# A two-layer language tower: one padded embedding table, weight quantisation moved to the embedding stage, and a reordered token loop

## The edit

Three things are done. The host lays the three tables into one of 50,259 rows of 384 floats: a token's values in the columns of its table, a 1.0 in the bias column of its table, zeros elsewhere; one indirect DMA a tile fetches finished rows straight into one of eight `cat` buffers, and the masks go. The weights of the feed-forward layer are loaded, quantised (VectorE, two instructions a tile over tiles 0 to 14) and transposed (one turn a tile from tile 18) inside the embedding stage, and the stage `quantise_weights` goes; the embedding's loops are written out. In the token loop the gate scores come first and signal SiLU by themselves, the input row is quantised three tiles ahead, its transpose stands between gate and up, and the down-projection is that of the tile before.

```diff
-def embed(nc, ids, tables, weights, biases, resid, stats, ident, tag):
+def embed(nc, ids, table, weights, biases, resid, stats, ident, ffn_weights, tag):
...
-        rows = [sb(f"rows{s}", [128, sum(EMB_DIMS)], F32) for s in range(N)]
-        cat = [sb(f"cat{s}", [128, 384], F32) for s in range(2)]
+        cat = [sb(f"cat{s}", [128, CAT_WIDTH], F32) for s in range(N)]
...
+        TURN_FROM = 18
+
+        def quant_steps_after(t):
+
+            return range(min(2 * t, FSTEPS), min(2 * t + 2, FSTEPS))
+
+        def turns_after(t):
+
+            return [t - TURN_FROM] if 0 <= t - TURN_FROM < len(fturns) else []
...
         @block.sync
         def _(sp):
...
+            for n, (w, _, tiles, _) in enumerate(jobs):
+                full = w.shape[0] // 128
+                sp.dma_start(frows[n][:, 0:full, :], w[0:full * 128, :].rearrange("(t p) d -> p t d", p=128)
+                             ).then_inc(frow_in[n], 16)
...
         @block.vector
         def _(dve):
             dve.wait_ge(ids_in, 16)
             chain = Chain(dve, prep)
             chain.step(nc.vector.tensor_copy(ids_f[:], ids_i[:]))
-            for k in range(3):
-                lo, hi = CUTOFFS[k], CUTOFFS[k + 1]
...
+            chain.step(nc.vector.tensor_scalar(index_f[:], ids_f[:], 1.0, 0.0, ALU.add, ALU.max))
+            chain.step(nc.vector.tensor_scalar(index[:], index_f[:], float(CUTOFFS[-1] + 1), None, ALU.min))
...
+            def quant_step(at):
+                n, k = at // Fp4.STEPS, at % Fp4.STEPS
+                _, _, tiles, width = jobs[n]
+                if k == 0:
+                    dve.wait_ge(frow_in[n], 32 if n < 2 else 16)
+                if at:
+                    dve.wait_ge(fsteps, at)
+                quant.step(k, frows[n][:].rearrange("p t d -> p (t d)"), tiles * width).then_inc(fsteps, 1)
+
+            for t in range(TILES):
+                for at in quant_steps_after(t):
+                    quant_step(at)
+                dve.wait_ge(stored, t + 1)
                 row_stats(nc, resid, stats, t).then_inc(measured, 1)
...
         @block.gpsimd
         def _(pool):
             pool.wait_ge(prep, PREP)
-            with pool.Fori(0, TILES // N) as i:
-                for g in range(N // GROUP):
-                    first = i * N + g * GROUP
...
+            for t in range(TILES):
+                if t >= N:
+                    pool.wait_ge(turned, t - N + 1)
+                nc.gpsimd.indirect_dma_start(cat[t % N][:], None, table, bass.IndirectOffsetOnAxis(
+                    ap=index[:, t:t + 1], axis=0)).then_inc(gathered[t % N], 16)
...
         @block.tensor
         def _(pe):
...
+            turn_cat(0)
             pe.wait_ge(w_in, 16 * (HALVES + 5))
-            every_tile(pe, step)
+            for t in range(TILES):
+                if t < TILES - 1:
+                    turn_cat(t + 1)
+                project(t)
+                for at in turns_after(t):
+                    turn_weights(at)
...
-def quantise_weights(nc, ident, w_up, w_gate, w_down, up_t, gate_t, down_t, tag):
...
 def fp4_mlp(nc, resid, mean, rstd, ident, up_t, gate_t, down_t, out, tag):
...
             def step(b, after):
                 for k in range(HS):
                     hstep(b, k)
-                    if after == 2:
-                        xstep(b.ahead(2), k)
-                    if k == FINISH_AT and not b.first:
-                        finish(b.ahead(-1))
+                    if after == 3:
+                        xstep(b.ahead(3), k)
+                    if k == FINISH_AT and two_before(b):
+                        finish(b.ahead(-2))
...
+            def gate(b):
                 pe.wait_ge(xcopied, b.n + 1)
                 if not b.first:
                     pe.wait_ge(hsteps, (b.n - 1) * HS + 1)
-                for ps, w in ((ps_g, gate_t), (ps_u, up_t)):
...
-                m.then_inc(scored, 1)
+                score(b, ps_g, gate_t).then_inc(gated, 1)
+
+            def up(b):
+                score(b, ps_u, up_t).then_inc(scored, 1)
...
             def step(b, after):
                 if after:
-                    score(b.ahead(1))
+                    gate(b.ahead(1))
+                if after >= 2:
+                    turn_x(b.ahead(2))
+                if after:
+                    up(b.ahead(1))
                 turn_h(b)
-                if after == 2:
-                    turn_x(b.ahead(2))
-                down(b)
+                if not b.first:
+                    down(b.ahead(-1))
...
             def silu(b):
-                act.wait_ge(scored, b.n + 1)
+                act.wait_ge(gated, b.n + 1)
+                if not b.first:
+                    act.wait_ge(hsteps, (b.n - 1) * HS + 1)
                 nc.scalar.activation(act_g[b.slot][:], ps_g[:, :, 0:HW], ACT.Silu).then_inc(silu_done, 1)
...
             def step(b, after):
                 if after:
                     silu(b.ahead(1))
+                if after >= 2:
+                    copy_x(b.ahead(2))
                 copy_h(b)
-                if after == 2:
-                    copy_x(b.ahead(2))
...
-def ffn_layer(nc, resid, stats, ident, a, out, tag):
+def ffn_layer(nc, resid, stats, ident, up_t, gate_t, down_t, out, tag):
...
         norm_stats(nc, stats, mean, rstd, tag + "n")
-        quantise_weights(nc, ident, a["w_up"], a["w_gate"], a["w_down"], up_t, gate_t, down_t, tag + "q")
         fp4_mlp(nc, resid, mean, rstd, ident, up_t, gate_t, down_t, out, tag + "m")
+
+
+def embedding_rows(z):
+
+    out = np.zeros((CUTOFFS[-1] + 2, CAT_WIDTH), np.float32)
+    at = 0
+    for k, d in enumerate(EMB_DIMS):
+        out[CUTOFFS[k] + 1:CUTOFFS[k + 1] + 1, at:at + d] = z[f"L0_tok_emb{k}"][0:CUTOFFS[k + 1] - CUTOFFS[k]]
+        out[CUTOFFS[k] + 1:CUTOFFS[k + 1] + 1, sum(EMB_DIMS) + k] = 1.0
+        at += d
+    return out
```

More of the change, by code:

```diff
@@ L35 @@
 CAT = sum(EMB_DIMS) + 3
+CAT_WIDTH = 384
 EXPERTS, FFN = 8, 816
@@ L528, in _, with __init__, step @@
             pool.wait_ge(made, 1)
-def embed(nc, ids, tables, weights, biases, resid, stats, ident, tag):
+DOWNWARDS = 1.0 - 2.0 ** -23
+class Fp4:
+    STEPS = 10
+    def __init__(self, nc, sb, name, n):
+        self.nc = nc
+        self.peak, self.scale, self.inv = (sb(f"{name}_{k}", [128, n // QUANT], F32) for k in ("peak", "scale", "inv"))
+        self.y, self.c = (sb(f"{name}_{k}", [128, n], F32) for k in "yc")
+    def step(self, k, x, n):
+        v, g = self.nc.vector, n // QUANT
+        wide = lambda t: t[:, 0:g].unsqueeze(2).to_broadcast([128, g, QUANT])
+        grouped = lambda t: t.rearrange("p (g q) -> p g q", q=QUANT)
+        peak, scale, inv, y, c = self.peak[:, 0:g], self.scale[:, 0:g], self.inv[:, 0:g], self.y[:, 0:n], self.c[:, 0:n]
+        if k == 0:
+            return v.tensor_reduce(peak, grouped(x), AX.X, ALU.max, apply_absolute_value=True)
+        if k == 1:
+            return v.tensor_scalar(scale, peak, 1.0 / 6.0, 1e-12, ALU.mult, ALU.max)
+        if k == 2:
+            return v.reciprocal(inv, scale)
+        if k == 3:
+            return v.tensor_scalar(inv, inv, DOWNWARDS, None, ALU.mult)
+        if k == 4:
+            return v.tensor_tensor(grouped(y), grouped(x), wide(self.inv), ALU.mult)
+        if k == 5:
+            return v.tensor_scalar(c.bitcast(I32), y.bitcast(I32), 0x7F800000, 0x00400000, ALU.bitwise_and, ALU.bitwise_or)
+        if k == 6:
+            return v.tensor_scalar(c, c, 1.5, 2.0 ** 22, ALU.max, ALU.mult)
+        if k == 7:
+            return v.tensor_tensor(y, y, c, ALU.add)
+        if k == 8:
+            return v.tensor_tensor(y, y, c, ALU.subtract)
+        return v.tensor_tensor(grouped(x), grouped(y), wide(self.scale), ALU.mult)
@@ L536, in embed @@
+def embed(nc, ids, table, weights, biases, resid, stats, ident, ffn_weights, tag):
     with ExitStack() as ctx:
         sb, pm, sem = alloc(nc, ctx, tag)
+        N = 8
         ids_i = sb("ids_i", [128, TILES], I32)
         ids_f = sb("ids_f", [128, TILES], F32)
-        low = sb("low", [128, TILES], F32)
         index_f = sb("index_f", [128, TILES], F32)
-        index = sb("index", [128, TILES, 3], I32)
-        mask = sb("mask", [128, 3, TILES], F32)
+        index = sb("index", [128, TILES], I32)
@@ L552, in embed @@
         ids_in, w_in = sem("ids_in"), sem("w_in")
+        jobs = [w + shape for w, shape in zip(ffn_weights, ((IT, DIM), (IT, DIM), (HALVES, INNER)))]
+        frows = [sb(f"frows{n}", [128, tiles, width], F32) for n, (_, _, tiles, width) in enumerate(jobs)]
+        quant = Fp4(nc, sb, "quant", IT * DIM)
+        ps_f = [pm(f"ps_f{s}", [128, 8, 128], F32) for s in range(2)]
+        ffilled = sem("ffilled")
+        frow_in = [sem(f"frow_in{n}") for n in range(len(jobs))]
+        fsteps, fturned, fcopied = sem("fsteps"), sem("fturned"), sem("fcopied")
+        FSTEPS = Fp4.STEPS * len(jobs)
+        fturns = [(n, m, 128 if n == 2 or m < IT - 1 else IREST)
```

(149 more changed lines are left out.)

67 lines of the change are left out of this document (1 added, 66 removed).

## What the kernel has to compute

```python
# embedding: three tables of widths 256, 64 and 16, each for a range of ids
for i in range(3):
    mask = (flat_x >= l) & (flat_x < r)
    e = embs[i][clip(flat_x - l)]
    out = out + where(mask[:, None], e @ ws[i].T + bs[i], 0.0)
out = out * 16.0

# feed-forward: blockwise FP4 (E2M1) quantise and dequantise along the last axis
def fp4_linear(x, w):
    return einsum('bsk,nk->bsn', fp4_quant_dequant(x), fp4_quant_dequant(w))
gate = fp4_linear(x, w_gate)          # 256 -> 704
y = fp4_linear(x, w_up)               # 256 -> 704
h = silu(gate) * y
return fp4_linear(h, w_down)          # 704 -> 256
```

## Where the time went without the edit

| what | value |
| --- | --- |
| median of three runs | 4784.64 us (4781.9 to 4787.27) |
| the profiled execution: its own time, its span | 4777.77 us, 4776.0 us |
| busy TensorE, VectorE, ScalarE, GpSimd | 4168.6, 3296.0, 2667.4, 474.1 us |
| 0 to 119 us (embedding): busy TensorE, VectorE, ScalarE, GpSimd | 59.78, 30.99, 21.24, 71.84 us |
| granted TensorE clock, 0 to 60 and 60 to 119 us | 0.89, 0.80 |
| 4400 to 4480 us: busy TensorE, VectorE; granted clock | 44.17, 66.90 us; 0.72 |
| 4480 to 4600 us (token loop): busy TensorE, VectorE; granted clock | 107.05, 113.31 us; 1.00 |

### Profiler output for the unedited kernel

The page is one execution under the profiler, slowest core; times in us unless marked ns, Lnnn a source line. Parts: engine busy times, 40 slices in busy tenths (PEclk is TensorE's granted clock), DMA queues, the critical chain, the costliest instruction groups (busy, mean ns, idle before and its releaser), DMA issues. The chain is left out here.

```text
span 4776.0 us, 106063 instructions
## 1 busy us (share of the span) xinstructions
PE 4168.6 (87%) x34736; PEld 1931.1 (40%) x34736; DVE 3296.0 (69%) x4089; ACT 2667.4 (56%) x5088; POOL 474.1 (10%) x859
## 2 busy tenths in 40 slices
PE   5659999999999966999999355999999999994788
PEld 3313333333333336777777232333333333322555
DVE  2479898898889835212222357989888988964898
ACT  1218787888888830333333121888888888881111
POOL 6100000000000000111111310000000000000000
PEclk8869999999999985999999776999999999997899
DMA  2221111111111011444444232111111111102000
GB/s 38 69 89 28 39 38 34 37 40 38 35 35 40 22 53 55 177 157 158 159 161 160 68 98 79 30 41 42 42 39 36 42 43 42 40 16 60 9 13 13
DMA packets 173478, 288.39 MB, mean 60 GB/s; under 512 B 75475, under 2 KB 129062, under 8 KB 167974
## 3 DMA queue, kind: packets, MB, share of 16 engines
q1 hardware_dynamic: 156950, 156.47, 11.0%
q0 software_dynamic: 16016, 125.37, 7.6%
HBM read 227.71 MB, written 53.22 MB: 59 GB/s over the span
## 5 line engine op out<-in xcount | busy, mean ns | idle before, releaser
L453 DVE TENSOR_REDUCE Ac_tile_max<-Ac_ps_max 128x1 f32<-128x1024 f32 x1024 | 1204.0, 1219 | 166.7 <-PE Ac_ps_max L367 142.5
L453 DVE TENSOR_REDUCE Bc_tile_max<-Bc_ps_max 128x1 f32<-128x1024 f32 x1024 | 1204.0, 1219 | 155.6 <-PE Bc_ps_max L367 131.5
L431 ACT ACTIVATE Ac_probs<-Ac_ps_s 128x512 f32<-128x512 f32 x2048 | 1110.4, 596 | 311.8 <-PE Ac_ps_s L384 263.8
L431 ACT ACTIVATE Bc_probs<-Bc_ps_s 128x512 f32<-128x512 f32 x2048 | 1110.4, 596 | 299.6 <-PE Bc_ps_s L384 251.2
L384 PE MATMUL Ac_ps_s<-Ac_q_rows,Ac_k_rows 99*32 99x512 bf16 x8192 | 638.6, 385 | 17.7 <-issue 11.2
L384 PE MATMUL Bc_ps_s<-Bc_q_rows,Bc_k_rows 105*32 105x512 bf16 x8192 | 632.5, 385 | 6.5 <-ACT Bc_probs L431 6.5
L1484 DVE SCALAR_TENSOR_TENSOR Me_prod<-Me_ps_h,Me_wts,Me_gated 128x256 f32<-128x256 f32 (+1 forms) x273 | 131.8, 483 | 619.6 <-ACT Me_gated L1456 602.5
L395 PE MATMUL Ac_ps_o<-Ac_probs,Ac_v_ones 128*32 128x512 f32 x4096 | 540.8, 602 | 9.8 <-ACT Ac_out_t L437 6.9
L395 PE MATMUL Bc_ps_o<-Bc_probs,Bc_v_ones 128*32 128x512 f32 x4096 | 538.2, 601 | 10.0 <-ACT Bc_out_t L437 7.1
L1424 PE MATMUL Me_ps_h<-Me_rows_t,Me_wts 128*128 128x256 f32 (+1 forms) x2184 | 492.3, 382 | 7.5 <-DMA Me_wts<-in_experts,Me_which 7.5
L365 PE MATMUL Bc_ps_max<-Bc_k_rows,Bc_q_rows 54*128 54x512 bf16 x1024 | 408.7, 443 | 69.7 <-DMA Bc_low_half<-in_alibi 27.5
(11 more groups left out here) (296 smaller groups left out, 3427.4 us busy)
## 6 DMA issues: line engine op xcount, KB each, us to landing
M_slot_out<-Me_outs SPq DMA_DIRECT2D x39, 256.0 KB
Ac_q_rows<-A_parts_q SPq DMA_DIRECT2D x128, 64.0 KB
Ac_k_rows<-A_parts_k SPq DMA_DIRECT2D x64, 128.0 KB
Ac_spread<-A_inv SPq DMA_DIRECT2D x128, 64.0 KB, 2.0
Bc_q_rows<-B_parts_q SPq DMA_DIRECT2D x128, 64.0 KB
Bc_k_rows<-B_parts_k SPq DMA_DIRECT2D x64, 128.0 KB
Bc_spread<-B_inv SPq DMA_DIRECT2D x128, 64.0 KB, 1.9
A_parts_q<-Ap_partsq SPq DMA_DIRECT2D x24, 256.0 KB, 2.4
```

What stands on the lines that cost most here:

```text
L431: nc.scalar.activation(probs[n % PROBS][:], ps_s[bank_turn(h, n) % 3][:], ACT.Exp, scale=scale).then_inc(exp_done, 1)
L453: nc.vector.tensor_reduce(tile_max[:, h.slot % 2, n // QB, n % QB // MW:n % QB // MW + 1], ps_max[p % 2][:].rearrange("p a n -> p (a n)"), ...
```

## Forecast, written ahead of the run

The prediction took GpSimd's gather issuing to bound the embedding, a lone quantising stage the end, and VectorE's wait for SiLU to cost the token loop: 49 + 46 + 16 = 111 us off 4784.64, so 4674 us, range 4640 to 4702.

## Timing with the edit

Change in run time: -3.3%.

The changed kernel takes 4627.56 us (median of four runs, 4623.52 to 4629.36) against 4784.5 us: 0.9671 of the time before, 95% interval 0.9654 to 0.9687, 157 us less. The range given, 4640 to 4702, does not hold it.

What follows compares the result with a forecast made beforehand.

Steps and rivals of the forecast that it cites:

- the number of gathers: Embedding stage: GpSimd's issuing of 96 gathers paces it at about 138 us; one gather a tile needs 46 us.
- The step that failed: Embedding stage: with one gather a tile, TensorE's transposes and projections, 93 us busy before, set the pace.
- 49 us off in all: Embedding stage: 138 us become about 93, and shorter preparation of the indices gives 4 us more.
- The term of 84 us: Embedding stage: TensorE's 93 us of transposes and projections, packed closely, were expected to take 84 us.
- The weights' stage: Quantising stage at the end: 6.2 + 11.8 + 28.5 = 46.5 us, less about 1 us for a barrier, 46 us off.
- 9 us to be added to the embedding: Embedding stage: the weights' transposes put between the tiles take some 9 us; VectorE's quantisation fits beside them.
- 18 us of VectorE's wait: Token loop: SiLU overlapping the up-projection and the down-projection filling the copy's wait take 18 us off a 23.0 us wait.
- 2 us back at the end: Token loop's end: one more down-projection ahead of the last gives back 2 us of the 18, leaving 16.
- the 4.5 us ahead of the first tile: Token loop: the part of VectorE's 23.0 us wait that the timeline puts ahead of the first tile.
- The slower way that the prediction named: Embedding stage: 1,536-byte rows beside the weights' loads make a tile over 7 us instead of 4.3; about 4800 us, chance 0.02.

## Afterwards

### Why the time fell further than predicted

**The main cause is the number of gathers.** GpSimd issued 96 of them, three for each of 32 tiles, one after the other, and that paced the embedding stage. With the changed kernel's one gather a tile cut into three of a third of the row, the stage went from 73.5 back to 145.6 us and the kernel from 4627.56 to 4702.31 us; with the gather of the change alone, the kernel already took 4674.97 us against 4783.35. The prediction named this cause and its direction.

**The step that failed is what TensorE needs once gathers no longer pace it.** The prediction put the transposes and projections at "84 us", closely packed from 93 us of records, and the stage at 93 us with the weights' transposes; 49 us off in all. The embedding became 84.8 us shorter, and this difference of 36 us is most of the 46 us by which the total was missed. The term of 84 us was mis-sized: with one gather a tile and the weights' work left out of the stage, TensorE was busy for 53.34 us of the 55 from 10 us on, and with the weights' transposes in it for 59.67 us. That records overlap was nearly allowed for: the 93.4 us of records before lay in 81.65 us of busy time, close to the 84. What it left out of account was the clock at which they ran. While gathers set the pace, the mean granted clock was 0.83, and six projections took 1.46 us in some tiles and 2.77 us in others; fed by one gather a tile, they took 1.46 us from the third tile on, the same records summed to 71.2 us, and a tile took 1.63 us. An estimate from the rows of before: a tile that ran at full clock took 1.84 us, 59 us for 32, so of the 31 us by which 84 exceeds 53 some 25 are the clock, and the rest is that a fed tile begins before the last has ended.

With three gathers a tile put back, the mean clock fell to 0.81 and the sum of the records rose to 92.5 us, so the low clock comes with that pace. It is not the waiting alone: late in that stage TensorE still waited 1.6 us in every tile of 3.7 us, with the weights' transposes between the tiles, and the granted clock was 1.00 there. What exactly lets the clock fall stays open.

That records overlap, as those of 93.4 us in 81.65 us do, is also what the Trainium skill says, in "TensorE: Matmul & The Clock Gate", section "Step-by-step: what each phase is for": the end of one matmul runs beside the start of the next, so that a row of them costs less than the sum of their latencies. The trace agrees, with 71.2 us of records in a stretch of 59.67 us of busy time that holds the weights' transposes too.

**The weights' stage was forecast well.** 46 us were to leave the end and 9 us to be added to the embedding by the weights' transposes. Measured by moving the stage back: 45.7 us and 8.8 us. The 8.8 us fit the forecast in part by luck: TensorE's busy time in the stage grew by 6.0 us with the transposes (59.88 against 53.91), and its wait for the first gathers by 3.1 us (11.8 against 8.7). VectorE's quantisation did fit beside the tiles. Yet the timed difference of that move was 24 us and not 37, since with the weights in the embedding the second attention layer took 1614.3 us instead of 1601.5.

**The token loop gained 20.4 us, not 16.** The prediction put 18 us of VectorE's wait down to SiLU and the copy, and gave 2 us back at the end. The wait fell from 23.0 to 2.4 us, the 4.5 us ahead of the first tile too (0.8 now), which were taken to stay; the wait ahead of the last results grew from 7.7 to 9.1 us, by 1.4. With SiLU alone put back to its late place the loop lost 6.8 us, and with the whole old loop 22.2 us: the early SiLU is the smaller part, the rest of the new order the larger.

**What nobody forecast lies in stages that were not touched.** The first attention layer became 10.3 us shorter and the second 14.2 us longer, which nearly cancels here. At the jump of the loop over the heads TensorE pauses for about 3 us in every program. In some programs a second pause of about 1 to 2 us follows, and a turn of the loop is some 2 us longer; before, the first layer had it, after, the second. Around the jumps the clock falls to 1.2 GHz, with the second pause or without it, and eight score matmuls then take 1.08 us instead of 0.61. Eighteen microseconds of idle time put ahead of the second layer did not take it away (1616.4 us). The Trainium skill, in "Runtime: NRT & Kernel Launch", section "Instruction fetch mechanics", says that a taken branch to instructions not at hand makes the engine wait while they are fetched; the pause of 3.26 us at such a jump, which the profile books as "issue" and in which an instruction fetch of 16 KB starts 0.4 us after TensorE's last matmul, agrees with that. No run here shows what decides on the second pause.

The slower way that the prediction named, rows of 1,536 bytes that arrive too slowly beside the weights' loads, did not come: TensorE waited 11.8 us in all for gathers, ahead of the first two tiles, against 8.7 us without those loads.

### What to carry to other kernels

When one engine is starved, don't take what it will need from its rows as they stand: those durations overlap, and part of them was taken at a clock that it need not have once it is fed. Look for tiles at full clock in the same trace: here they had six projections in 1.46 us, others in 2.77, and 32 tiles of the faster kind come to 59 us, far nearer to the 53 that were needed than the 84 that were forecast.

Fetch by as few indirect DMAs as the data allows: here a gather costs GpSimd about 1.25 us for 128 rows, be they 512 bytes or 1,536, and more while VectorE quantises.

Before a part of a change is judged by the total, compare the stages that it doesn't touch; two programs with the same loop can differ by over 10 us in it.

### What the hardware showed beyond that

A gather of 128 rows took GpSimd 0.94 us and 0.30 us of "issue" in every form seen: rows of 1,536 bytes (after), of 512 bytes (three gathers), and of 1,024, 256 and 64 bytes (before). Some records are longer, which brought the means to 1.26 us after and 1.06 us with three gathers. They go with VectorE's work: in the changed kernel 15 of 32 gathers took 1.36 to 2.55 us, all of them beside the long quantising instructions of VectorE on the weights (128 x 1,408 and 128 x 1,536); with the quantising moved out of the stage, 31 of 32 took 0.94 or 0.95 us, and the first 1.15 us. With one gather a tile and eight buffers TensorE did not wait for it; where gathers set the pace, it shows.

The same attention layer took 1600 to 1602 us in three kernels and 1613 to 1616 us in five; all five quantise the weights in the embedding stage. The second pause of TensorE at the loop's jump goes with it; its cause is open.
